# The edge stage of a four-layer GNN: edges as rows, and messages summed as three bf16 parts

**Trace summary.** How to read it: one execution, slowest core, us unless ns; L and a number is a source line. 1 busy time by engine, 2 the same in 40 slices (tenths; PEclk the granted TensorE clock), 3 DMA queues, 4 the chain that set the end, 5 groups by cost and what they waited for, 6 DMA issues and landing times.

```text
span 4144.8 us, 126573 instructions
## 1 busy us (share of the span) xinstructions
PE 3480.3 (84%) x39351; PEld 2728.6 (66%) x39352; DVE 2197.5 (53%) x6634; ACT 1755.6 (42%) x3890; POOL 1591.2 (38%) x1694
## 2 busy tenths in 40 slices
PE   6984378888886998989978988999889989989895
PEld 2442244444444988989967777887677877777774
DVE  9999889999997021021153443444343443333345
ACT  7973078888885000000043333343333333333332
POOL 1000100000000000000057777777777777777775
PEclk9996589999998999999989898898997898998997
DMA  1000012222225988888732222222222222222222
GB/s 46 4 3 1 19 75 99 108 108 108 102 100 215 363 290 316 312 311 319 267 90 55 56 55 53 57 57 55 55 55 55 55 55 56 55 55 55 56 56 42
DMA packets 182862, 444.87 MB, mean 107 GB/s; under 512 B 52923, under 2 KB 111555, under 8 KB 156959
## 3 DMA queue, kind: packets, MB, share of 16 engines
q1 hardware_dynamic: 131503, 387.98, 27.0%
q0 software_dynamic: 51040, 53.55, 5.9%
q10 hardware_dynamic: 144, 1.05, 0.1%
HBM read 356.29 MB, written 86.12 MB: 107 GB/s over the span
## 4 chain that ended last, share of the span: by engine, by line
PE 37%; DVE 16%; issue 14%; POOL 13%; DMA 11%; ACT 3%; POOLq 3%; ACTq 1%; DVEq 1%; SPq 0%; PEldq 0%
PE ps L1576 16%; POOL x L1089 13%; DMA x<-b_table,gidx 10%; DVE x L558 9%; PE ps L1550 8%; DVE rows L712 4%; PE ps L1726 3%; PE ps L1736 3%; PE ps L1748 3%; POOLq L1080 3%; PE ps L1723 3%; ACT stage L1306 1%; ACT ps L1290 1%; PE ps L1469 1%; POOL x L1037 1%
## 5 line engine op out<-in xcount | busy, mean ns | idle before, releaser
L1089 POOL DMA_INDIRECT x<-b_table,gidx x1568 | 1491.1, 951 | 487.0 <-issue 403.5
L1550 PE MATMUL ps<-rows 128*128 128x448 bf16 x2272 | 615.8, 399 | 147.9 <-DVE rows L712 67.5
L934 DVE TENSOR_TENSOR x<-x,ps 128x256 f32<-128x256 f32 x440 | 185.3, 421 | 937.6 <-ACT x L1400 934.8
L1550 PEld LDWEIGHTS ps<-rows 128*128 128x128 bf16 x2272 | 329.0, 145 | 434.7 <-issue 308.3
L712 DVE TENSOR_SCALAR rows<-iota_c,x 128x448 bf16<-128x448 bf16 x2272 | 579.1, 339 | 26.8 <-PE ps L1550 25.4
L1736 PE MATMUL ps<-w2cat,x 65*128 65x128 f32 x3520 | 552.3, 304 | 0.0
L1748 PE MATMUL ps<-x 128*128 128x65 f32 x3520 | 487.2, 285 | 70.0 <-DVE x L934 69.1
L1726 PEld LDWEIGHTS ps<-ident,x 128*64 128x64 f32 x3520 | 476.2, 155 | 103.5 <-issue 37.5
L1726 PE MATMUL ps<-ident,x 128*64 128x128 f32 x3520 | 526.1, 299 | 0.0
L1748 PEld LDWEIGHTS ps<-x 128*128 128x128 f32 x3520 | 465.6, 206 | 84.8 <-DVE x L934 84.5
L1723 PE MATMUL ps<-x 128*64 128x512 bf16 x1320 | 417.0, 430 | 123.4 <-issue 103.9
(11 more groups left out here) (271 smaller groups left out, 2981.4 us busy)
## 6 DMA issues: line engine op xcount, KB each, us to landing
rows<-adjacency SPq DMA_DIRECT2D x90, 1024.0 KB, 5.2
adjacency<-stage SPq DMA_DIRECT2D x50, 1568.0 KB, 5.2
x<-adjacency SPq DMA_DIRECT2D x60, 1024.0 KB, 5.1
x<-src_rows SPq DMA_DIRECT2D x440, 128.0 KB
rows<-adjacency SPq DMA_DIRECT2D x90, 544.0 KB, 5.1
x<-adjacency SPq DMA_DIRECT2D x60, 544.0 KB, 5.5
x<-b_table,gidx POOLq DMA_INDIRECT x1568
key_rows<-x ACTq DMA_DIRECT2D x1, 1024.0 KB, 4.3
```

Of the source, the lines that this page charges most:

```text
L1089: e.indirect_dma_start(out=BGT[:, s, j, :], out_offset=None, in_=b_table, in_offset=bass.IndirectOffsetOnAxis(ap=gidx[:, u * G + j:u * G + ...
L1550: e.matmul(psf[:, bass.ds(at_bank, WIN)], hot_src[:, k // HOTS, :, k % HOTS], hot_dst[:, k % HOTS, :], start=False, stop=False, skip_group ...
```

**Old kernel.**

| what | value |
|---|---|
| median of 3 runs | 4151.54 us (4146.45 to 4172.95) |
| the profiled execution | 4146.53 us, span 4144.8 us |
| granted TensorE clock, mean | 0.906 |
| busy, TensorE / its weight loads | 3480.3 / 2728.6 us |
| busy, VectorE / ScalarE / GpSimd | 2197.5 / 1755.6 / 1591.2 us |

**Task.**

```python
src, dst = edge_index
pair_emb = concatenate([node_emb[src], node_emb[dst]], axis=-1)
h = relu(pair_emb @ W1 + b1)
interaction = h @ W2 + b2
gate = sigmoid(interaction @ Wg + bg)
gated = interaction * gate
summed = segment_sum(gated, src, num_segments=N)
counts = segment_sum(ones(E), src, num_segments=N)
pooled = summed / maximum(counts, 1.0)[:, None]
x = layernorm(x + pooled)
```

**Change tried.**

`edge_rows` now makes the A rows of 128 edges in a [128 x 64] layout, with the one-hot as weights. VectorE adds B, and TensorE turns the sum by transposes. The gated message is split by VectorE into three bf16 parts, which TensorE sums with a bf16 one-hot. The order of the work moves by one or two items on each engine.

```diff
-        OS = ring(4, G * P, F32).rearrange("p s (j n) -> p s j n", j=G)
+        OS = ring(4, G * P, BF16).rearrange("p s (j n) -> p s j n", j=G)
-        MG = ring(2, G * (D + 1), F32).rearrange("p s (j f) -> p s j f", j=G)
+        MG = ring(2, G * D, F32).rearrange("p s (j f) -> p s j f", j=G)
+        MP = ring(2, 3 * G * (D + 1), BF16).rearrange("p s (k j f) -> p s k j f", k=3, j=G)
...
+            def add_b(i, s):
+                e.wait_ge(rows_ready, i + 1)
+                e.wait_ge(b_copied, i + 1)
+                e.tensor_tensor(BT[:, s, :], ps[:, 6 + s % 2, 0:G * D], BT[:, s, :], ALU.add).then_inc(b_added, 1)
+            def hot(i, s, j):
+                return e.tensor_scalar(OS[:, s, j, :], iota_b[:], src_items[:, bass.ds(G * i + j, 1)], None,
+                                       ALU.is_equal)
...
-            def gated(i, u, first):
+            def gated_parts(i, u, first, i_hot, s_hot, first_hot):
                 e.wait_ge(gate_ready, i + 1)
                 if not first:
                     e.wait_ge(sum_ready, i - 1)
+                v, parts = MG[:, u, :, :], MP[:, u, :, :, 0:D]
+                e.tensor_tensor(v, SG[:, u, :, :], ps[:, 2 + u, :].rearrange("p (j f) -> p j f", j=G)[:, :, 0:D],
                                 ALU.mult).then_inc(gated_ready, 1)
+                if not first_hot:
+                    e.wait_ge(sum_ready, i_hot - 3)
+                hot(i_hot, s_hot, 0)
+                e.wait_ge(gated_ready, i + 1)
+                e.tensor_copy(parts[:, 0, :, :], v).then_inc(msg_split, 1)
+                hot(i_hot, s_hot, 1)
+                e.wait_ge(msg_split, 3 * i + 1)
+                e.tensor_tensor(v, v, parts[:, 0, :, :], ALU.subtract).then_inc(msg_split, 1)
+                hot(i_hot, s_hot, 2)
+                e.wait_ge(msg_split, 3 * i + 2)
+                e.tensor_copy(parts[:, 1, :, :], v).then_inc(msg_split, 1)
+                hot(i_hot, s_hot, 3).then_inc(os_ready, 1)
+                e.wait_ge(msg_split, 3 * i + 3)
+                e.tensor_tensor(parts[:, 2, :, :], v, parts[:, 1, :, :], ALU.subtract).then_inc(msg_parts, 1)
...
                 for s in range(4):
                     i = 4 * r + s
+                    add_b(i - 2, (s + 2) % 4)
                     make_hot_t(i, r, s, False)
-                    gated(i - 2, s % 2, False)
-                    add_sum(i - 3, (s + 1) % 2)
-                    make_hot(i, s, False)
+                    gated_parts(i - 4, s % 2, False, i - 1, (s + 3) % 4, False)
+                    add_sum(i - 5, (s + 1) % 2)
...
-                    hidden(i, s % 2, False)
+                    hidden(i - 1, (s + 1) % 2, False)
+                    gate(i - 2, s % 2, False)
                     copy_part(i + 2, (s + 2) % 4, False)
-                    gate(i - 1, (s + 1) % 2, False)
...
-            def hidden(i, s, first):
+            def edge_rows(i, s, first):
                 e.wait_ge(at_ready, i + 1)
                 e.wait_ge(ot_ready, i + 1)
-                e.wait_ge(b_copied, i + 1)
-                for k in range(3):
-                    e.matmul(ps[0:D, u, :], AT[:, s, k * D:(k + 1) * D], OT[:, u, :], start=(k == 0), stop=False,
-                             skip_group_check=True)
+                if not first:
+                    e.wait_ge(b_added, i - 1)
+                for j in range(G):
+                    for k in range(3):
+                        ins = e.matmul(ps[:, 6 + s % 2, j * D:(j + 1) * D], OT[:, s % 2, j * P:(j + 1) * P],
+                                       AT[:, s, k * D:(k + 1) * D], start=(k == 0), stop=(k == 2))
+                ins.then_inc(rows_ready, 1)
+            def turn_rows(i, s, first):
+                e.wait_ge(b_added, i + 1)
                 if not first:
                     e.wait_ge(h_ready, i - 1)
+                e.sem_inc(turn_passed, 1)
                 for j in range(G):
-                    ins = e.matmul(ps[0:D, u, j * P:(j + 1) * P], BT[:, s, j * D:(j + 1) * D], ident[:], start=False,
-                                   stop=(j == G - 1), skip_group_check=True)
+                    ins = e.transpose(ps[0:D, s % 2, j * P:(j + 1) * P], BT[:, s, j * D:(j + 1) * D], ident[:])
                 ins.then_inc(h_ps_ready, 1)
...
                 for j in range(G):
-                    ins = e.matmul(ps[:, 4 + u, 0:D + 1], OS[:, s, j, :], MG[:, u, j, :], start=(j == 0),
-                                   stop=(j == G - 1))
+                    for k in range(3):
+                        w = D if k else D + 1
+                        ins = e.matmul(ps[:, 4 + u, 0:w], OS[:, s, j, :], MP[:, u, k, j, 0:w],
+                                       start=(j == 0 and k == 0), stop=(j == G - 1 and k == 2), skip_group_check=True)
                 ins.then_inc(sum_ready, 1)
...
                     i = 4 * rnd + s
-                    hidden(i, s, False)
-                    interact(i - 1, (s + 1) % 2, False)
-                    sum_edges(i - 2, (s + 2) % 4, False)
+                    edge_rows(i, s, False)
+                    turn_rows(i - 1, (s + 3) % 4, False)
+                    interact(i - 2, s % 2, False)
+                    sum_edges(i - 3, (s + 1) % 4, False)
```

More of the change, by code:

```diff
@@ L400, in build_gnn @@
         h_ps_ready = sem("h_ps_ready")
+        rows_ready = sem("rows_ready")
+        b_added = sem("b_added")
+        turn_passed = sem("turn_passed")
         h_ready = sem("h_ready")
@@ L405, in build_gnn @@
         sum_ready = sem("sum_ready")
+        msg_split = sem("msg_split")
+        msg_parts = sem("msg_parts")
         sum_taken = sem("sum_taken")
@@ L897, in _ @@
             b_rows(EG - 1)
-            q.done(e.memset(MG[:, :, :, D:D + 1], 1.0))
+            q.done(e.memset(MP[:, :, 0, :, D:D + 1], 1.0))
             q.done(e.memset(H[D:D + 1, :, :], 1.0))
@@ L916, in make_hot_t @@
                 if not first:
-                    e.wait_ge(h_ps_ready, i - 1)
+                    e.wait_ge(rows_ready, i - 1)
                 e.tensor_scalar(OT[:, s % 2, :], SROW[:, s, :], part_f[:, 0:1], None,
                                 ALU.is_equal).then_inc(ot_ready, 1)
+            def add_b(i, s):
[5 more added lines that the diff above has]
+                                       ALU.is_equal)
             def make_hot(i, s, first):
@@ L925, in make_hot @@
                 for j in range(G):
-                    ins = e.tensor_scalar(OS[:, s, j, :], iota_f[:], src_items[:, bass.ds(G * i + j, 1)],
-                                          None, ALU.is_equal)
+                    ins = hot(i, s, j)
                 ins.then_inc(os_ready, 1)
-            def gated(i, u, first):
+            def gated_parts(i, u, first, i_hot, s_hot, first_hot):
                 e.wait_ge(gate_ready, i + 1)
@@ L933, in gated, with last_parts @@
                     e.wait_ge(sum_ready, i - 1)
-                e.tensor_tensor(MG[:, u, :, 0:D], SG[:, u, :, :],
-                                ps[:, 2 + u, :].rearrange("p (j f) -> p j f", j=G)[:, :, 0:D],
+                v, parts = MG[:, u, :, :], MP[:, u, :, :, 0:D]
+                e.tensor_tensor(v, SG[:, u, :, :], ps[:, 2 + u, :].rearrange("p (j f) -> p j f", j=G)[:, :, 0:D],
                                 ALU.mult).then_inc(gated_ready, 1)
+                if not first_hot:
[12 more added lines that the diff above has]
+                e.tensor_tensor(parts[:, 2, :, :], v, parts[:, 1, :, :], ALU.subtract).then_inc(msg_parts, 1)
+            def last_parts(i, u):
+                e.wait_ge(gate_ready, i + 1)
+                e.wait_ge(sum_ready, i - 1)
+                v, parts = MG[:, u, :, :], MP[:, u, :, :, 0:D]
+                e.tensor_tensor(v, SG[:, u, :, :], ps[:, 2 + u, :].rearrange("p (j f) -> p j f", j=G)[:, :, 0:D],
+                                ALU.mult).then_inc(gated_ready, 1)
+                e.wait_ge(gated_ready, i + 1)
+                e.tensor_copy(parts[:, 0, :, :], v).then_inc(msg_split, 1)
+                e.wait_ge(msg_split, 3 * i + 1)
+                e.tensor_tensor(v, v, parts[:, 0, :, :], ALU.subtract).then_inc(msg_split, 1)
+                e.wait_ge(msg_split, 3 * i + 2)
+                e.tensor_copy(parts[:, 1, :, :], v).then_inc(msg_split, 1)
+                e.wait_ge(msg_split, 3 * i + 3)
+                e.tensor_tensor(parts[:, 2, :, :], v, parts[:, 1, :, :], ALU.subtract).then_inc(msg_parts, 1)
             def add_sum(i, u):
@@ L947, in _ @@
             e.sem_inc(sum_taken, 1)
-            for i in range(4):
-                make_hot_t(i, 0, i, i < 2)
+            for i in range(8):
                 if i >= 2:
[L951 to L955, removed]
+                    add_b(i - 2, (i - 2) % 4)
+                make_hot_t(i, i // 4, i % 4, i < 2)
+                if i >= 4:
+                    gated_parts(i - 4, i % 2, i < 6, i - 1, (i - 1) % 4, i < 5)
+                elif i >= 1:
+                    make_hot(i - 1, i - 1, True)
+                if i >= 5:
+                    add_sum(i - 5, (i - 5) % 2)
```

(81 more changed lines are left out.)

**Forecast.** The prediction took GpSimd's gathers to bound the edge stage; gains of up to 25 us, 4 us for the deeper pipeline and 16 us for slower gathers nearly cancel, giving 4150 us, no change, range 4115 to 4215.

**Outcome.** New time over old: 1.0118, so slower.

The changed kernel took 4199.42 us (median of 10 runs, 4194.94 to 4210.0) against 4150.41 us (10 runs, 4138.95 to 4172.95): a ratio of 1.0118, 95% interval 1.0099 to 1.0136. It is 49 us slower. Its profiled execution took 4204.44 us, with a span of 4202.7 us.

The account below looks back on a forecast made before the run.

Parts of the forecast that it names:

- What bounds the stage: Edge stage, about 2150 to 4100 us: GpSimd's gathers set the pace, instructions and gaps together 1942 of 1950 us.
- TensorE's gain: Spread of A (411.6 us), message sum and additions of B (519.4 us) get cheaper on TensorE, off the path.
- The gain of up to 25 us: Edge stage: 1540 gathers at 1.25 us take 1925 us, so a faster rest gives back about 25 us, 0.6%.
- The deeper pipeline: End of the edge stage: one item more, about 4 us.
- VectorE's load: VectorE per item: five new steps, at most 0.42 us each, 2.1 us; 3.9 us in all fits into 4.48 us.
- The gathers' length: GpSimd's gathers in the edge stage: slightly slower, 10 ns more on 1568 is 16 us.
- The slow case of 0.07 us on every gather: Busier VectorE lengthens each gather from 0.94 to 1.01 us: 110 us on 1568 gathers, 4260 us; slower at all: 0.23.

**Why the prediction was wrong.**

The forecast was 4150 us and no change; the kernel took 4199.42 us, 1.2% more than before.

**The main cause.** The change is 49 us slower because the split's two subtractions on VectorE read both inputs from SBUF and hold up GpSimd's gathers, which set the pace of the edge stage. A gather that started 0.07 to 0.12 us behind such a subtraction took 1.11 to 1.16 us instead of 0.94. That was so for 252 of 1465 gathers counted (286 in all took over 1.04 us), and the mean over 1568 rose from 951 to 985 ns, which is 53.8 us. With the first input of both subtractions in PSUM, at the same length and in the same place in the order, the kernel took 4145.97 us against 4146.16 us before, and the mean gather 948 ns. (That kernel subtracts from the product before the gate, so it times the work but leaves the true split out.) The other way round, two subtractions per item with both inputs in SBUF, added to the kernel before, cost it 22 us of 4156; with one input in PSUM they cost nothing (ratio 0.9994).

**What bounds the stage: right.** The prediction read that GpSimd's gathers set the pace, and that TensorE's gain would lie off the path. After the change GpSimd again fills 1947 of 1950 us, and its gaps over the run went from 487.0 to 484.2 us while TensorE's busy time in a stretch of 500 us fell from 464 to 410 us. With the subtractions taken out of the gathers' way, all the work saved on TensorE still brought no measurable gain (ratio 0.9999).

**The gain of up to 25 us: too large.** It took every microsecond over a pitch of 1.25 us per gather for waiting that a faster rest would give back. In the run with the PSUM operand the gathers took (1486.3 + 486.1) / 1568 = 1.258 us each, against (1491.1 + 487.0) / 1568 = 1.262 us before. So only 6 us of it were there, and of these only 0.9 us lay in the gaps; the rest came from slightly shorter gathers.

**The deeper pipeline: a small term, as forecast.** One item more at the end was priced at 4 us. From the end of the last gather to the end of the run it was 51.9 us, against 49.7 us before.

**VectorE's load: it fits, as forecast.** The estimate was 3.9 us of an item's 4.48, with each of the five new steps priced at 0.42 us, one after another. VectorE was busy 334.5 of 500 us, about 3.1 us per item: the two copies were shorter (0.30 and 0.36 us), and steps overlap in the timeline. Of the 419.3 us for which it sat idle ahead of the product with the gate, 419.1 us ended with ScalarE's gate.

**The gathers' length: the step that failed.** That gathers get longer was named, as the strongest way to a slower time, but it was laid to a busier VectorE and priced low. The sum took 10 ns per gather, 16 us, and let that cancel against the gain. Measured were 34 ns and 53.8 us. The slow case of 0.07 us on every gather, 110 us, was too much on the other side: only gathers that begin shortly behind a subtraction are hit, most of them by about 0.2 us. A busier VectorE is not the reason, for with one input in PSUM it is as busy and the gathers are as short as before. The operands should have told: the new subtractions are the only steps of the stage's loop whose two tensor inputs both lie in SBUF. The product with the gate, as long and of the same size, reads one input from PSUM, and the gathers that started at the same distance behind it took 0.94 or 0.95 us in the trace of before.

The one gather of 1.01 us from which the 0.07 us was read, at 3005.62 us, has a neighbour too. VectorE's four one-hots of an item are being made while it starts:

```profile
3004.92 0.90 DVE L926 TENSOR_SCALAR x<-iota_f,stage 128x128 f32<-128x128 f32 x4
```

In the trace of the kernel before, from 2200 to 4100 us, 167 of 1499 gathers took 0.96 us or more, and in 156 of them a one-hot was running 0.13 us after their start; of the shorter ones this holds for 237 of 1332. So that length goes with a step that was there before the change, not with the new ones. That the one-hots cause it is not shown by an experiment.

The Trainium skill's page "SBUF — State Buffer" (Who interferes with whom) says that a VectorE instruction with two SBUF inputs contends with a GpSimd instruction that reads SBUF, and that one with at most one SBUF input outside the two-port modes does not. The traces agree for the subtractions and the gathers, which read their indices from SBUF: 1.11 to 1.16 us against 0.94 us at the same distance. The same page of the Trainium skill (SBUF: two separate sides) says that whichever of the two starts first gets the shared pair of ports for its whole instruction. The gathers that wait agree, ending 0.81 or 0.82 us after the subtraction's end in the cases shown; but a subtraction that begins inside a gather is not held to the gather's end: the mean subtraction takes 416 to 418 ns, as long as the product with the gate, and the longest that began inside a gather took 0.45 us.

**One part alone.** With edges as rows and the float32 sum kept, the kernel took 4288.37 us: the granted clock was 0.50 in a stretch in which TensorE was busy for all 500 us, and the gathers, at 949 ns, waited for the items (gaps of 583.5 us over the run, 487.0 before). The bf16 sum brings TensorE down to 410 of 500 us at a clock of 0.62 and so repairs what the first half would cost; its split then costs the 49 us. Why the clock falls under the new work is not settled by these runs.

**What to carry to other kernels.**

Where GpSimd's gathers set the pace, price work moved to VectorE by where its operands lie and not only by its length: here two inputs in SBUF beside a gather cost the gather about 0.2 us, and the same work with one input in PSUM cost nothing. Look at the distribution of the pacing instruction's length and at what began just ahead of the long ones; the mean of 985 ns hides that a fifth of the gathers are about 0.2 us late. Since the loss hangs on phase, a new order on the other engine can move the time (from 4199 to 4212 us when one one-hot changed its place), so a small difference between two orders says little about the orders themselves.

**What was not expected of the hardware.**

The delay depends on the distance to a few hundredths of a microsecond. With the split's copies reading PSUM, gathers 0.04, 0.12 and 0.16 us behind the subtraction's start took 1.19, 1.11 and 1.08 us, and one that began after a subtraction had ended took 0.95 us. The opposite direction shows too: a copy from float32 to bf16 within SBUF that began 0.56 us after a gather's start took 0.51 us, against 0.28 us for the other copy of the same item (timeline of the changed kernel):

```profile
3005.53 0.94 POOL L1140 DMA_INDIRECT x<-b_table,gidx  x1 [0.30 <-issue]
...
3006.09 0.51 DVE L956 CAST x<-x 128x256 bf16<-128x256 f32 x1
...
3007.17 0.28 DVE L962 CAST x<-x 128x256 bf16<-128x256 f32 x1
```

Of the 825 such copies from 2200 to 4100 us, the 307 that began 0.5 to 0.8 us after a gather's start took 0.40 us on the mean, the others 0.29. When the copies read PSUM instead, each took 0.41 or 0.42 us wherever it began.

And TensorE's granted clock was lower where it was busy for less of the time: 0.87 with 464 of 500 us busy before, 0.62 with 410 after. With edges as rows alone it was 0.50, its lower level of 1.2 GHz, though TensorE never paused.
